# The second gate product of the first layer's FFN: read by ScalarE, multiplied by GpSimd, instead of one VectorE operation

## The edit

ScalarE reads the second product from PSUM with its scale into `ffn_gated`, at the half steps 41, 44, 47 and 50 where VectorE had its operation. GpSimd multiplies it in place by the activated first product at 44, 46, 48 and 50. TensorE's next product waits for ScalarE's read; the first hidden product waits for the read and for all four GpSimd products.

```diff
-    f_gated = signal("vector", "f_gated", FK, FK)
+    f2_read = signal("scalar", "f2_read", FK, FK)
+    f_gated = signal("gpsimd", "f_gated", FK, FK)
...
         def f_second(s, m):
...
-                pe.wait_ge(f_gated.sem, f_gated.at(s, m))
+                pe.wait_ge(f2_read.sem, f2_read.at(s, m))
...
         def f_hidden1(s, m, k):
             if k == 0 and m == 0:
+                pe.wait_ge(f2_read.sem, f2_read.at(s))
                 pe.wait_ge(f_gated.sem, f_gated.at(s))
...
+        def f_second_read(s, m):
+            act.wait_ge(f2_ready.sem, f2_ready.at(s, m + 1))
+            if m == 0:
+                act.wait_ge(f3_ready.sem, f3_ready.at(s - 1))
+            nc.scalar.activation(fg[:, m, :], p_f[:, :], ACT.Copy,
+                                 scale=W("w2_s")[:, m:m + 1]).then_inc(f2_read.sem, 1)
...
+            if at in (41, 44, 47, 50):
+                f_second_read(s, (at - 41) // 3)
...
-        def f_gate(s, m):
-
-            dve.wait_ge(f2_ready.sem, f2_ready.at(s, m + 1))
-            if m == 0:
-                dve.wait_ge(f_silu.sem, f_silu.at(s))
-                dve.wait_ge(f3_ready.sem, f3_ready.at(s - 1))
-            nc.vector.scalar_tensor_tensor(out=fg[:, m, :], in0=p_f[:, :],
-                                           scalar=W("w2_s")[:, m:m + 1], in1=fr[:, m, :],
-                                           op0=ALU.mult, op1=ALU.mult).then_inc(f_gated.sem, 1)
...
-            if at in (41, 44, 47, 50):
-                f_gate(s, (at - 41) // 3)
...
+        def f_gate(s, m):
+            pool.wait_ge(f2_read.sem, f2_read.at(s, m + 1))
+            if m == 0:
+                pool.wait_ge(f_silu.sem, f_silu.at(s))
+            nc.gpsimd.tensor_tensor(fg[:, m, :], fg[:, m, :], fr[:, m, :], ALU.mult).then_inc(f_gated.sem, 1)
...
+            if at in (44, 46, 48, 50):
+                f_gate(s, (at - 44) // 2)
```

## The program it belongs to

```python
def _tlin(x, w, s):
    return jnp.einsum('bsi,oi->bso', x, w) * s
h = jax.nn.silu(_tlin(x, w1_w, w1_s)) * _tlin(x, w2_w, w2_s)   # 512 hidden
h = jax.nn.gelu(_tlin(h, h1_w, h1_s), approximate=False)
h = jax.nn.gelu(_tlin(h, h2_w, h2_s), approximate=False)
return _tlin(h, w3_w, w3_s)
```

## The kernel as it stood

| | before |
|---|---|
| median of three runs | 4266.77 us |
| the profiled execution | 4259.42 us, span 4257.6 us |
| PE busy | 3661.6 us (86%) |
| DVE busy | 3510.0 us (82%) |
| ACT busy | 2351.1 us (55%) |
| POOL busy | 2090.1 us (49%) |
| POOL state products, L1062 | 512 of 2360 ns mean, 1203.2 us |
| DVE scans, L903 | 512 of 2286 ns mean, 1170.5 us |
| DVE drives, L895 | 512 of 1225 ns mean, 627.0 us |

### One profiled run, no edit

One profiled execution on the slowest core, in us unless ns is written; L12 is line 12 of the kernel. 1 busy time (PEld: TensorE's weight loads), 2 busy tenths in 40 slices (PEclk: granted clock), 3 DMA queues, 4 the chain that ended last, 5 costly groups with the idle time before them and its releaser, 6 DMA issues. The chain is left out here.

```text
span 4257.6 us, 53006 instructions
## 1 busy us (share of the span) xinstructions
PE 3661.6 (86%) x12710; PEld 1296.8 (30%) x12710; DVE 3510.0 (82%) x5404; ACT 2351.1 (55%) x3591; POOL 2090.1 (49%) x1353
## 2 busy tenths in 40 slices
PE   6788887888878888788874899999999969999999
PEld 2222222222222222222222233333333334444444
DVE  6999999999999999999961888988888857677766
ACT  4666656666566665666641366666666623333332
POOL 3888788887788878888761122221221210000000
PEclk8898988989889898898996789999998979999999
DMA  4111211112111121111211111111111100000000
GB/s 145 60 55 36 70 60 60 55 35 70 60 60 55 35 70 60 60 54 36 70 50 62 61 46 61 53 38 61 54 37 61 54 7 5 5 5 5 7 6 8
DMA packets 109279, 201.60 MB, mean 47 GB/s; under 512 B 12222, under 2 KB 35662, under 8 KB 108654
## 3 DMA queue, kind: packets, MB, share of 16 engines
q1 hardware_dynamic: 109038, 199.49, 14.3%
HBM read 160.17 MB, written 37.29 MB: 46 GB/s over the span
## 5 line engine op out<-in xcount | busy, mean ns | idle before, releaser
L1062 POOL TENSOR_TENSOR state<-state,c_rep 128x1024 f32<-128x1024 f32 x512 | 1203.2, 2360 | 353.0 <-DVE state L903 337.4
L903 DVE TENSOR_TENSOR_SCAN state<-decay,p_drive 128x1024 f32<-128x1024 f32 x512 | 1170.5, 2286 | 57.2 <-DVE p_drive L895 19.1
L1746 DVE TENSOR_REDUCE row_max<-p_scores 128x1 f32<-128x512 f32 x1088 | 684.2, 679 | 149.2 <-PE p_scores L1492 147.3
L1640 ACT ACTIVATE probs_T<-p_scores_T 128x512 f32<-128x512 f32 x1024 | 562.9, 597 | 334.7 <-PE p_scores_T L1510 329.8
L715 ACT ACTIVATE decay<-dt_rep,a_neg 128x511 f32<-128x511 f32 x1030 | 673.1, 711 | 106.5 <-DVE state L903 105.0
L895 DVE TENSOR_TENSOR p_drive<-dtu_rep,p_b 128x1024 f32<-128x1024 f32 x512 | 627.0, 1225 | 51.7 <-DMA dtu_rep<-dt_dtu 7.3
L472 PE MATMUL p_y<-state,w 128*32 128x512 f32 x2064 | 616.0, 680 | 41.0 <-DVE u L867 41.0
L1492 PE MATMUL p_scores<-k_stack,q_stack 72*128 72x512 bf16 x1088 | 448.6, 425 | 33.7 <-DMA q_stack<-q_k_scratch 19.9
L1510 PE MATMUL p_scores_T<-q_stack,k_stack 75*128 75x512 bf16 x1024 | 409.0, 409 | 55.4 <-DMA q_stack<-minus_max_parts 43.5
L461 PE MATMUL p_b<-b_parts,pick_b 128*128 128x512 bf16 x514 | 211.7, 412 | 261.1 <-DVE p_drive L895 260.9
L734 ACT ACTIVATE ffn_raw<-p_ffn,w 128x512 f32<-128x512 f32 x208 | 142.4, 685 | 501.4 <-PE p_ffn L532 265.1
(11 more groups left out here) (236 smaller groups left out, 4832.7 us busy)
## 6 DMA issues: line engine op xcount, KB each, us to landing
c_rep<-c_scratch SPq DMA_DIRECT2D x136, 256.0 KB, 3.1
dt_rep<-dt_scratch SPq DMA_DIRECT2D x130, 256.0 KB, 3.2
dtu_rep<-dt_scratch SPq DMA_DIRECT2D x130, 256.0 KB, 3.0
k_stack<-q_k_scratch SPq DMA_DIRECT2D x216, 96.0 KB
q_stack<-q_k_scratch SPq DMA_DIRECT2D x216, 96.0 KB
dt_scratch<-dt_dtu SPq DMA_DIRECT2D x34, 512.0 KB, 3.9
q_k_scratch<-q_k_parts SPq DMA_DIRECT2D x36, 384.0 KB, 2.8
w<-w_in SPq DMA_DIRECT2D x1, 4456.0 KB, 14.6
```

The source lines that it names most:

```text
L903: nc.vector.tensor_tensor_scan(flat(pair(hs, j)), flat(pair(dA, j)), flat(p_dr[:, :, :]), 0.0, ALU.mult, ALU.add).then_inc(scanned.sem, 1)
L1062: nc.gpsimd.tensor_tensor(pair(hs, j), pair(hs, j), crep[:, j % NG0, :].unsqueeze(1).broadcast_to([P, 2, T]), ALU.mult)\
L1640: nc.scalar.activation(pt[:, i % RP, :], p_st[i % 2][:, :], ACT.Exp).then_inc(exped.sem, 1)
L1746: nc.vector.tensor_reduce(mx[:, j, h:h + 1], p_s[i % 3][:, :], AX.X, ALU.max).then_inc(maxed.sem, 1)
```

## A guess before measuring

VectorE was taken to bound the first layer's loop, busy 1905 of 2050 us. A late drive, 69 us, plus most of 30 to 50 us for a lower clock gave about 95 us: 4360 us, range 4312 to 4405.

## Measured

The kernel now needs 2.2% more time.

| | before | after |
|---|---|---|
| median | 4264.33 us (4 runs) | 4356.74 us (4 runs, 4351.38 to 4372.62) |
| ratio | | 1.0222, 95% interval 1.0187 to 1.0257 |
| span of the profiled execution | 4257.6 us | 4349.2 us |
| first to last scan of the first layer | 64.0 to 2187.4 us | 66.0 to 2274.3 us |
| last read of the FFN's output in the first layer | 2293.6 us | 2385.5 us |

The change made the kernel 92 us slower, 2.2%. The spans differ by 91.6 us. Of these, 84.9 us lie between the first scan and the last ((2274.3 - 66.0) - (2187.4 - 64.0)), which is 5.3 us in each of the 16 passes; 2.0 us lie before the first scan, which no gate precedes, 5.0 us in the FFN that drains behind the last scan, and the second layer is unchanged (4349.2 - 2385.5 = 1963.7 us, before 4257.6 - 2293.6 = 1964.0 us).

A forecast was written before the change was run, and what follows sets the result against it.

The forecast's parts named there:

- VectorE saves 2.9 us a pass, 46 us, and bounds the loop: First layer's loop: four operations of 0.72 us leave VectorE in each of 16 passes; alone, an end near 4221 us.
- the other side: First layer's loop: GpSimd catches up sooner or the spread's slack covers the lateness, VectorE's saving stays, 4221 us; faster 0.06.
- GpSimd's backlog puts the fourth product at 1244.5 us on the clock of the pass before: GpSimd, behind products of pairs 22 to 25: four new products take about 5 us; last block was ready at 1236.3.
- The drive of pair 28 comes 3.8 us later without the clock, about 4.3 us a pass in the end, 69 us: TensorE spreads B late, drive at about 1247.4 instead of 1243.61; hidden products fill TensorE, so no recovery over 16 passes.
- The lower clock adds 2 to 3 us a pass, 30 to 50 us: TensorE's hidden products, after some 9 us idle: a start at lower clock adds this; most of it was taken.
- ScalarE's reads replace VectorE's and are done before GpSimd comes to them: Gate's second product: ScalarE's reads have nearly the length of VectorE's and finish before GpSimd needs them.
- The two terms: First layer's loop: 69 us for the late drive plus most of 30 to 50 us for the lower clock, about 95.

## Looking back

### Why the prediction was right

The prediction was 4360 us, 4312 to 4405, slower; measured were 4356.74 us. The main cause of the slowdown is the order of GpSimd's work: the last gated block is ready 8.0 us later, behind the backlog of state products and the three gate products before it, and TensorE, which runs in order, can't spread B for pair 28 until it has used that block. So VectorE, the engine that bounds the loop, stalls, for 7.16 us in the pass that was looked at and for 125.5 us over the loop, where it had no such stall before; it is busy for 37.0 us less and idle elsewhere for 3.6 us less, and the loop is 84.9 us longer. With the four products narrowed to a sixteenth, and the rest of the multiplication left out, the kernel still took 4293.97 us against 4264.21 us before; with the split of B moved behind the products, which then end 3.5 us earlier, it took 4318.68 us, against 4356.74 us; with only two of the four blocks moved 4256.52 us, which can't be told from before.

- **VectorE saves 2.9 us a pass, 46 us, and bounds the loop.** It bounds the loop, but the saving was mis-sized: it was busy for 37.0 us less, 2.3 us a pass. The drives of pairs 20 and 21, with one operation less between them, are 4.81 us apart before and 4.15 us after, 0.66 us less and not the 0.72 us of the operation, which overlaps its neighbours a little. The forecast of 4360 us doesn't rest on this term, the 4221 us of the other side does.
- **GpSimd's backlog puts the fourth product at 1244.5 us on the clock of the pass before.** Right: measured 1244.31, with both passes set equal at the drive of pair 20. The state product of pair 22 starts at 1230.16 in both.
- **The drive of pair 28 comes 3.8 us later without the clock, about 4.3 us a pass in the end, 69 us.** The path is right, the size too large. With ten unused products keeping TensorE busy through the wait, so at full clock, the drive came 3.1 us later, and the loop was 59.3 us longer than before, 3.7 us a pass. Most of the difference from 3.8 us is the distance from the start of the spread to the drive: the prediction put 0.9 us there, with the unused products it was 0.42 us (1277.58 to 1278.00). What comes behind that drive, some 0.5 us a pass in the prediction, was 0.6 us.
- **The lower clock adds 2 to 3 us a pass, 30 to 50 us.** This step was mis-sized. In one pass TensorE's first products took 3.75 us instead of 1.99 us, at a granted clock of 0.50 up to 1294.0 us, after 11.31 us of idle time. With TensorE kept busy the stall in a pass was 2.0 us shorter (7.16 to 5.15), and the loop 25.6 us, 1.6 us a pass. The Trainium skill, TensorE: Matmul & The Clock Gate, § What's actually happening, states that the clock is 1.2 GHz in an idle state and 2.4 GHz in a busy one; the trace agrees, with 0.50 granted behind the idle time and 1.00 from 1295.3 us. The sum took only 26 us of the 30 to 50 (95 less 69), which is what was measured, but the prediction gives no reason for that discount: here it was lucky.
- **What the sum left out.** The two terms gave 95 us for the loop, where 84.9 us were measured. In the profiled execution 7 us that no term had make up for most of that. Behind the last scan the drained FFN took 5.0 us more (111.2 us, before 106.2; 108.1 with the narrowed products). And the first scan started 2.0 us later, at 66.0 us, which isn't the gate's doing: it starts at 64.4 and 64.6 us with the same gate and the products narrowed or the split moved. So the time came out close partly because errors offset each other.
- **ScalarE's reads replace VectorE's and are done before GpSimd comes to them.** Right: its last read ended at 1279.18, GpSimd used it at 1288.34. With ScalarE's read and VectorE multiplying in SBUF, VectorE's stalls for the spread were 4.0 us in 1900 us, against 109.6 us with GpSimd multiplying. That kernel took 4315.84 us, 1.2% more than before. Its loop was 39.3 us longer, because the multiplication took 1.43 us instead of 0.73 us; the rest lies in the second layer and is open.
- **The way to the other side**, that the slack of the spread covers the lateness, is what happens when two blocks are moved: in one pass the spread is ready 0.95 us before the drive wants it, and the loop is 16.9 us shorter than before.

### What to carry to other kernels

An engine's average idle share says nothing of the place where work is put: GpSimd was free for a fifth of the loop and for no microsecond of the 10.7 us in which TensorE waited for its last product. Before work is moved to it, look in the timeline for back-to-back runs there, add the new work at their end, and compare with the slack of the first consumer; where consumers run in order, count also what stands behind them. Here two pieces fitted into the slack and cost nothing that could be measured, while all four cost 92 us; three were not tried.

### What the runs showed of the hardware

- With ScalarE reading the second product and VectorE multiplying in SBUF, the multiplication of 128x512 took 0.69 us where GpSimd was idle (in the drained FFN); in one pass of the loop, beside GpSimd's products, the four took 0.85, 1.68, 1.55 and 1.64 us. The operation with one input in PSUM, in the kernel before, stayed at 0.73 us there. GpSimd was slower too: the state product that overlapped the first of them took 2.83 us, otherwise 2.36, and the four of pairs 22 to 25 took 10.17 us instead of 9.29. The Trainium skill, SBUF — State Buffer, § Who interferes with whom, states that a VectorE instruction with two SBUF inputs contends with a GpSimd instruction that reads SBUF; these numbers agree. So reading both inputs from SBUF, where one came from PSUM, doubled the cost of an operation here.
- With all four blocks moved, TensorE had a granted clock of 1.00 ahead of its idle time of 11.3 us, 0.50 (the level of 1.2 GHz) in the products behind it, up to 1294.0 us, and 1.00 again from 1295.3 us. With two blocks moved, the same products took the same 3.75 us after a wait of only 2.70 us, but there the clock was low before: the spread ahead of the wait took 0.61 us instead of 0.38.
- The second layer, from the last read of the first layer's FFN output to the end, has the same instructions in all seven kernels (VectorE ran 3662 of them in each) and took 1953.9 us (two blocks moved) to 1984.5 us (ScalarE reads, VectorE multiplies) in their profiled executions, 1964.0 us before. The mean granted clock in it was 0.93, 0.91 and 0.92. What is done in the first layer is better read from its own loop than from the whole time.
